# A joint scan of two recurrences: products in one scale, the rest term beside them in PSUM, one sum per evaluation, gate products spread over four gaps

**Profile.** One profiled execution on the slowest core, in us unless ns is written; L12 is line 12 of the kernel. 1 busy time (PEld: TensorE's weight loads), 2 busy tenths in 40 slices (PEclk: granted clock), 3 DMA queues, 4 the chain that ended last, 5 costly groups with the idle time before them and its releaser, 6 DMA issues. The chain is left out here.

```text
span 5079.0 us, 196645 instructions
## 1 busy us (share of the span) xinstructions
PE 4805.2 (95%) x83680; PEld 3823.3 (75%) x83680; DVE 2818.9 (56%) x16413; ACT 1521.6 (30%) x6006; POOL 298.5 (6%) x867
## 2 busy tenths in 40 slices
PE   9999989799999999999997599999999999999999
PEld 4335654599999999999997587889999999444444
DVE  3210020489999999989988735675554332344421
ACT  1101111234444444444443322233322222233320
POOL 1010010001011111111111100000000000000000
PEclk7899989655555555555555599999989999999999
DMA  2202430000000000000001000023320000100000
GB/s 82 108 31 86 164 126 17 15 4 5 5 5 5 5 5 5 5 5 5 5 5 53 3 20 1 2 85 99 90 91 3 3 2 3 47 8 8 9 7 33
DMA packets 52290, 159.57 MB, mean 31 GB/s; under 512 B 13873, under 2 KB 14001, under 8 KB 46272
## 3 DMA queue, kind: packets, MB, share of 16 engines
q1 hardware_dynamic: 45408, 130.70, 7.7%
q0 software_dynamic: 3712, 12.29, 0.7%
q10 hardware_dynamic: 2304, 4.20, 0.2%
HBM read 129.63 MB, written 17.17 MB: 29 GB/s over the span
## 5 line engine op out<-in xcount | busy, mean ns | idle before, releaser
L628 PE MATMUL k_ps<-k_hl,k_wlo 128*128 128x8 f16 x16384 | 606.5, 169 | 137.7 <-ACT k_hl L704 136.8
L628 PEld LDWEIGHTS k_ps<-k_hl,k_wlo 128*128 128x128 f16 x16384 | 532.6, 105 | 173.9 <-ACT k_hl L704 155.6
L632 PE MATMUL k_ps<-k_hl,k_whi 128*128 128x16 f16 x16384 | 588.3, 174 | 4.2 <-DVE k_lz L832 4.2
L632 PEld LDWEIGHTS k_ps<-k_hl,k_whi 128*128 128x128 f16 x16384 | 516.1, 104 | 5.5 <-DVE k_lz L832 5.5
L628 PE MATMUL g_ps<-g_hl,g_wlo 128*128 128x8 f16 x12288 | 436.6, 168 | 37.4 <-DVE g_hl L782 32.4
L632 PE MATMUL g_ps<-g_hl,g_whi 128*128 128x16 f16 x12288 | 441.5, 174 | 0.3 <-DVE g_hl L746 0.3
L628 PEld LDWEIGHTS g_ps<-g_hl,g_wlo 128*128 128x128 f16 x12288 | 387.1, 104 | 43.3 <-DVE g_hl L782 37.5
L704 ACT ACTIVATE k_hl<-k_q 128x32 f16<-128x32 f32 x768 | 176.5, 230 | 742.9 <-DVE k_q L739 742.9
L632 PEld LDWEIGHTS g_ps<-g_hl,g_whi 128*128 128x128 f16 x12288 | 387.1, 104 | 0.5 <-DVE g_hl L746 0.5
L1461 DVE TENSOR_REDUCE t_NM<-t_ps 128x1 f32<-128x512 f32 x256 | 165.0, 686 | 211.9 <-PE t_ps L1327 211.9
L1232 DVE TENSOR_TENSOR HQ<-p_ior,p_pm 128x2048 f32<-128x2048 f32 x61 | 139.4, 2290 | 216.9 <-PE p_sim L1051 216.9
(11 more groups left out here) (339 smaller groups left out, 8913.6 us busy)
## 6 DMA issues: line engine op xcount, KB each, us to landing
GRZ<-expert_places SPq DMA_DIRECT2D x64, 512.0 KB, 4.9
wm<-in_w_dram SPq DMA_DIRECT2D x4, 2816.0 KB, 10.5
GRZ<-in_w_dram SPq DMA_DIRECT2D x4, 2816.0 KB, 10.4
m_w<-in_w2a_dram SPq DMA_DIRECT2D x8, 1280.0 KB, 12.6
GRZ<-in_ue_dram SPq DMA_DIRECT2D x8, 1024.0 KB, 8.0
GRZ<-in_x_nat_dram SPq DMA_DIRECT2D x4, 1024.0 KB, 10.4
XT<-in_xT_dram SPq DMA_DIRECT2D x1, 4096.0 KB, 27.4
expert_rows<-wm SPq DMA_DIRECT2D x1, 4096.0 KB, 16.9
```

Of the source, the lines that this page charges most:

```text
L628: T.matmul(P[:,j,1,:],lo[:,kc,(m0+j)*128:(m0+j+1)*128],x[:,kc,0,:],start=(j==0 and kc==0),stop=False,skip_group_check=True)
L632: i=T.matmul(P[:,j,:,:],hi[:,kc,(m0+j)*128:(m0+j+1)*128],x[:,kc,:,:],start=False,stop=kc==KC-1,skip_group_check=True)
```

**Starting point.**

| What | Value |
|---|---|
| median of 3 runs | 5077.66 us (5077.62 to 5078.98) |
| span of the profiled execution | 5079.0 us |
| PE busy | 4805.2 us (95%), 83680 matmuls |
| DVE busy | 2818.9 us (56%) |
| ACT busy | 1521.6 us (30%) |
| POOL busy | 298.5 us (6%) |
| 1200 to 1400 us: PE, DVE, ACT busy, granted clock | 194.93, 180.67, 82.92 us, 0.50 |
| 2800 to 2900 us: PE, DVE, ACT busy, granted clock | 58.02, 76.76, 30.84 us, 0.50 |

**Reference program.**

```python
# layer 1, mixing: one step
h_r,h_z,h_n = split(h @ W_hh + b_hh)
r = sigmoid(i_r + h_r); z = sigmoid(i_z + h_z)
n = tanh(i_n + r*h_n)
h = (1-z)*n + z*h
# layer 2, mixing: one evaluation, four to a step
dq = q - q**3/3 - p + drive + tanh(q) @ coupling.T + bias
dp = EPSILON*(q + ALPHA - BETA*p)
# step: q + DT/6*(dq1+2*dq2+2*dq3+dq4), p likewise, both clipped to +-20
```

**Change tried.** Every quantity of the integration is kept in the scale of the products' partial sums (1/US, with the step's weight folded into the scale of tanh and square), so that both partial sums and the rest term can be added without factors. `total` writes the rest term into PSUM next to the two sums, and `end` is one `tensor_reduce` over three columns. The bias of the n gate is stored in PSUM once and summed in the same way. tanh writes its fp16 result to a tile of its own, and ScalarE then writes the copy of it scaled by S for the high products. The gate products are issued in pieces of one block of rows: 6, 7, 7 and 4 of the 24 blocks in the four gaps. The update gate's last block of products moves behind the fourth evaluation, and its argument, sigmoid and the new state into the first evaluation of the next step. In `retrieve_experts` one activation takes the scale of its input as a factor.

```diff
-        psk=[c.enter_context(nc.psum_tensor(f'k_ps{i}',[128,512],F32)) for i in range(2)]
+        psk=c.enter_context(nc.psum_tensor('k_ps',[128,1024],F32))
+        kat=[(448,480,512),(576,768,384)]
+        kpart=lambda k,s: psk[:,kat[k%2][s]:kat[k%2][s]+32]
+        ksum=lambda k: psk[:,448:544].rearrange('p (s x) -> p x s',s=3) if k%2==0 else psk[:,384:960].rearrange('p (s x) -> p x s',s=3)[:,0:32,:]
...
             def evaluate(t,k):
                 e.wait_ge(k_hi,t*4+k+1)
-                group(psk[k%2],clo,chi,kl,0,k_lo,t*4+k+1,k_mm)
+                for j in range(KC): products_low(kout[k%2],clo,kx,0,j)
+                e.wait_ge(k_hS,t*4+k+1)
+                e.wait_ge(k_lo,t*4+k+1)
+                for j in range(KC): i=products_high(kout[k%2],chi,kl,0,j)
+                i.then_inc(k_mm,1)
...
-                evaluate(t,0); gate(s,N_)
-                evaluate(t,1); gate(s,R_)
-                evaluate(t,2); gate(s,Z_)
-                evaluate(t,3); experts(s)
+                evaluate(t,0)
+                gate_low(s,R_,0,4); gate_low(s,N_,0,2)
+                evaluate(t,1)
+                gate_low(s,N_,2,4); gate_high(s,R_,0,4); gate_high(s,N_,0,1)
+                evaluate(t,2)
+                gate_high(s,N_,1,4); gate_low(s,Z_,0,4)
+                evaluate(t,3)
+                gate_high(s,Z_,0,4); experts(s)
...
-                    A.activation(kl[:,:,0,:],m4(src),ACT.Tanh).then_inc(k_hi,1)
-                    A.activation(Tt[:],src,ACT.Tanh).then_inc(k_t,1)
+                    A.activation(kx[:],m4(src),ACT.Tanh,scale=uq[k]).then_inc(k_hi,1)
+                    A.activation(Tt[:],src,ACT.Tanh,scale=uq[k]).then_inc(k_t,1)
+                    e.wait_ge(k_hi,t*4+k+1)
+                    A.activation(kl[:,:,0,:],kx[:],ACT.Copy,scale=S).then_inc(k_hS,1)
                     if k==0: e.wait_ge(k_q0,t+1)
-                    A.activation(sq[:],q[:,k,:],ACT.Square).then_inc(k_sq,1)
+                    A.activation(sq[:],q[:,k,:],ACT.Square,scale=uq[k]).then_inc(k_sq,1)
                     if k==0:
-                        A.activation(AQ[:,0,:],q[:,0,:],ACT.Copy,scale=h*a*EPS-1).then_inc(k_aq,1)
+                        if t>0: sig_z(s-1)
+                        A.activation(AQ[:,0,:],q[:,0,:],ACT.Copy,scale=(h*a*EPS-1)/6).then_inc(k_aq,1)
...
-                    else: tanh_n(s); sig_z(s)
+                    else: tanh_n(s)
...
             def total(t,k,base,n_base):
                 ch.after(max(at['g'],n_base))
-                at['S']=ch.did(stt(Sk[:],g[:],-cs[k]/3,base))
+                stt(kpart(k,2),g[:],cg[k],base).then_inc(k_S,1)
             def end(t,k):
-                P=view(psk[k%2])
                 e.wait_ge(k_mm,t*4+k+1)
-                ch.after(at['S'])
-                n_v=ch.did(stt(m4(v[:]),P[:,1],cs[k]*US,m4(Sk[:])))
-                ch.after(n_v)
-                stt(m4(qn[:] if k==3 else q[:,k+1,:]),P[:,0],cs[k]/SW,m4(v[:])).then_inc(k_q,1)
+                e.wait_ge(k_S,t*4+k+1)
+                V.tensor_reduce(qn[:] if k==3 else q[:,k+1,:],ksum(k),AX.X,ALU.add).then_inc(k_q,1)
...
             for t in range(NT):
                 s=t+LEAD
-                if t>0: upd(s-1)
+                e.wait_ge(k_q0,t+1)
+                n_G=ch.did(stt(G0[:],p[:],-BETA*6/h,q[:,0,:]))
+                e.wait_ge(k_u,t+1)
+                n_Q=ch.did(stt(Q[:,0,:],q[:,0,:],1/3,E0[:]))
+                if t>0: pre(s-1,Z_)
                 low_part(t,0)
-                if t>0: state_half(s-1)
+                if t>0: arg(s-1,Z_)
                 cubic(t,0)
...
+                ch.after(max(n_G,n_Q))
+                n_Q1=ch.did(stt(Q[:,1,:],G0[:],-a*EPS*h/6,Q[:,0,:]))
                 total(t,0,Q[:,0,:],n_Q)
+                if t>0: upd(s-1); state_half(s-1); state_full(s-1)
+                end(t,0)
```

More of the change, by code:

```diff
@@ L581, in scan @@
         c0=sb('s_c0',[128,32]); warm=sb('s_warm',[128,32])
-        hl=sb('g_hl',[128,KC,2,NB],F16); HS=sb('g_HS',[128,2,KC,TL,NB])
-        b1=sb('g_b1',[128,32]); hn=sb('g_hn',[128,32]); a1=sb('g_a1',[128,2,32]); ar_=sb('g_ar',[128,32]); az=sb('g_az',[128,32])
-        rg=sb('g_r',[128,32]); zg=sb('g_z',[128,32]); tq=sb('g_t',[128,32]); w=sb('g_w',[128,32]); n=sb('g_n',[128,32]); dd=sb('g_d',[128,32]); mm_=sb('g_m',[128,32]); hS=sb('g_hS',[128,32])
+        hx=sb('g_hx',[128,KC,NB],F16); hl=sb('g_hl',[128,KC,2,NB],F16); HS=sb('g_HS',[128,2,KC,TL,NB])
@@ L587, in scan @@
+        hn=sb('g_hn',[128,32]); a1=sb('g_a1',[128,2,32]); ar_=sb('g_ar',[128,32]); az=sb('g_az',[128,32])
+        rg=sb('g_r',[128,32]); zg=sb('g_z',[128,32]); tq=sb('g_t',[128,32]); w=sb('g_w',[128,32]); n=sb('g_n',[128,32]); dd=sb('g_d',[128,32]); mm_=sb('g_m',[128,32])
         wb=wm[:,0:2048].rearrange('p (d n) -> p d n',d=4); bb=sb('l_bb',[128,4]); ar=wm[:,2048:2592].rearrange('p (d n) -> p d n',d=4); bw=wm[:,2592:3104]
         io=sb('l_io',[128,8]); io16=sb('l_io16',[128,128]); mx=sb('l_mx',[128,1]); mk=sb('l_mk',[128,8]); ix=sb('l_ix',[128,1]); ht=sb('l_ht',[128,128]); hm=sb('l_hm',[128,128])
-        kl=sb('k_hl',[128,KC,2,NB],F16); Tt=sb('k_T',[128,32]); lz=sb('k_lz',[128,1]); sq=sb('k_sq',[128,32])
@@ L591, in scan @@
-        q=sb('k_q',[128,4,32]); qn=sb('k_qn',[128,32]); p=sb('k_p',[128,32]); pn=sb('k_pn',[128,32]); g=sb('k_g',[128,32]); Sk=sb('k_S',[128,32]); v=sb('k_v',[128,32])
+        kx=sb('k_hx',[128,KC,NB],F16); kl=sb('k_hl',[128,KC,2,NB],F16); Tt=sb('k_T',[128,32]); lz=sb('k_lz',[128,1]); sq=sb('k_sq',[128,32])
+        q=sb('k_q',[128,4,32]); qn=sb('k_qn',[128,32]); p=sb('k_p',[128,32]); pn=sb('k_pn',[128,32]); g=sb('k_g',[128,32]);
         Q=sb('k_Q',[128,3,32]); K2=sb('k_K2',[128,32]); X=sb('k_X',[128,4,32]); W=sb('k_W',[128,3,32])
-        bi=sb('k_bias',[128,32]); D=sb('k_D',[128,32]); E0=sb('k_E0',[128,32]); G0=sb('k_G0',[128,32]); AQ=sb('k_AQ',[128,2,32]); AP=sb('k_AP',[128,32]); B0=sb('k_B',[128,2,32])
@@ L594, in scan @@
-        psk=[c.enter_context(nc.psum_tensor(f'k_ps{i}',[128,512],F32)) for i in range(2)]
+        bi=sb('k_bias',[128,32]); D=sb('k_D',[128,32]); Ds=sb('k_Ds',[128,32]); E0=sb('k_E0',[128,32]); G0=sb('k_G0',[128,32]); AQ=sb('k_AQ',[128,2,32]); AP=sb('k_AP',[128,32]); B0=sb('k_B',[128,2,32])
+        psk=c.enter_context(nc.psum_tensor('k_ps',[128,1024],F32))
+        kat=[(448,480,512),(576,768,384)]
+        kpart=lambda k,s: psk[:,kat[k%2][s]:kat[k%2][s]+32]
+        ksum=lambda k: psk[:,448:544].rearrange('p (s x) -> p x s',s=3) if k%2==0 else psk[:,384:960].rearrange('p (s x) -> p x s',s=3)[:,0:32,:]
@@ L600, in scan @@
         l_h=sem('l_h'); l_ht=sem('l_ht'); l_tr=sem('l_tr'); l_hm=sem('l_hm'); l_o=sem('l_o'); l_x=sem('l_x')
-        k_q=sem('k_q'); k_q0=sem('k_q0'); k_hi=sem('k_hi'); k_t=sem('k_tanh'); k_sq=sem('k_sq'); k_lo=sem('k_lo'); k_mm=sem('k_mm'); k_p=sem('k_p'); k_u=sem('k_u'); k_out=sem('k_out'); k_D=sem('k_D'); k_aq=sem('k_aq'); k_ap=sem('k_ap'); s_d=sem('dve')
+        k_q=sem('k_q'); k_q0=sem('k_q0'); k_hi=sem('k_hi'); k_t=sem('k_tanh'); k_sq=sem('k_sq'); k_hS=sem('k_hS'); k_lo=sem('k_lo'); k_mm=sem('k_mm'); k_p=sem('k_p'); k_u=sem('k_u'); k_out=sem('k_out'); k_D=sem('k_D'); k_Ds=sem('k_Ds'); k_S=sem('k_S'); k_aq=sem('k_aq'); k_ap=sem('k_ap'); s_d=sem('dve')
         m4=lambda x: x.rearrange('p (m b) -> p m b',m=KC)
-        view=lambda P: P[:,0:64].rearrange('p (m s b) -> p s m b',m=KC,s=2)
+        parts=lambda P: P[:,0:96].rearrange('p (s x) -> p x s',s=3)
         R_,Z_,N_=range(3)
@@ L606, in scan @@
         kap=a*EPS*BETA
-        cs=[a,a,h,h/6]
         e2=h*h*EPS/6
@@ L610, in scan @@
         cG=6-6*kap+4*kap**2-2*kap**3
-        cC=-2/3+e2*(1-kap); cD=-e2*(1-kap+kap**2)
+        cC=-2/3+e2*(1-kap)-2.0**-24; cD=-e2*(1-kap+kap**2)
+        uq=[US*h/6,US*a,US*a,US*h]
+        cg=[-h/18,-a/3,-a/3,-h/3]
         b=c.enter_context(nc.Block())
@@ L623, in _ @@
         def _(e):
[L624 to L633, removed]
@@ L634, in gate, with products_low, products_high @@
-            def gate(s,x):
-                if s>=NT: return
-                if x==N_: e.wait_ge(g_hi,s+1)
-                group(psg[x],wlo,whi,hl,x*4,g_lo,s+1,g_mm[x])
+            def products_low(P,lo,x,m0,j):
+                for kc in range(KC):
+                    T.matmul(P[:,1,j*NB:(j+1)*NB],lo[:,kc,(m0+j)*128:(m0+j+1)*128],x[:,kc,:],start=(j==0 and kc==0),stop=False,skip_group_check=True)
+            def products_high(P,hi,x,m0,j):
+                for kc in range(KC):
+                    i=T.matmul(P[:,:,j*NB:(j+1)*NB],hi[:,kc,(m0+j)*128:(m0+j+1)*128],x[:,kc,:,:],start=False,stop=kc==KC-1,skip_group_check=True)
+                return i
@@ new lines, in _, with gate_low, gate_high @@
+            gsum=lambda x: psg[x][:,0:64].rearrange('p (s x) -> p s x',s=2)
+            kout=[psk[:,448:512].rearrange('p (s x) -> p s x',s=2),psk[:,576:960].rearrange('p (s x) -> p s x',s=2)[:,:,0:32]]
+            def gate_low(s,x,j0,j1):
+                if s>=NT: return
+                if x==R_ and j0==0: e.wait_ge(g_hi,s+1)
```

(109 more changed lines are left out.)

**After the run.** Change in run time: -0.28%.

The changed kernel takes 5065.3 us (median of 12 runs, 5052.23 to 5075.62), the kernel before 5078.8 us in the same rounds (12 runs, 5061.8 to 5084.86). The ratio is 0.9972, with a 95% interval of 0.996 to 0.9983: about 14 us are saved, where 120 were forecast.

What follows compares the result with a forecast made beforehand. A chain of waits in the joint scan was taken as the bound. Savings of 95 us in 227 joint steps, 20 in 29 steps without gates and some 5 in 29 gate-only steps make 120: about 4955 us, range 4890 to 5020.

Steps and rivals of the forecast that it cites:

- the 16 gate products after the fourth evaluation "fit easily": Joint scan, gap behind the fourth evaluation: 16 gate matmuls take 0.42 us, against about 0.75 us left in the gap.
- The forecast's own way to the slower side: First evaluations: state chain holds VectorE and TensorE 0.6 us longer, 136 us, about 5090 us; slower by over 0.2%: chance 0.07.
- A chain of waits, not any engine's total work, sets the time: Joint scan: the loop of four evaluations, 1.82 us each, sets the step; taking out 96 gate matmuls hardly shortens it.
- The forecast of 6.95 us for the average step: Joint steps: 2.0 + 3 x 1.65 = 6.95 us each, saving 227 x 0.42 = 95 us.
- The saving by the sum: Each evaluation but the first: one sum, 0.245 us, replaces operations of 0.42 us, saving about 0.17 us: 1.65 instead of 1.82.
- Those 29 steps: Scan steps without gates, 7.29 us each before: 4 x 0.17 us saved per step, 20 us in all.
- The additional copy on ScalarE: In the evaluations: it hides behind 16 low products; no time was counted for it.
- The average of 7.37 us per joint step, taken as the basis: Joint scan before the change: 227 steps with gates take about 7.37 us each, from which 0.42 us was to be saved.
- The first evaluation was counted as 2.0 us: Joint steps: argument, sigmoid, multiplication and new state, about 0.23 us each, run ahead of its sum; no gain there.
- The other three were counted as 1.65 us: Joint steps, second to fourth evaluation: about 0.17 us saved in each, 1.65 us instead of 1.82.
- The 29 gate-only steps were to save 5 us: Steps of gates alone: some 5 us saved in all.

**Why the prediction was wrong.**

**The main cause.** The change holds two parts of opposite sign. The one sum with its common scale, and what goes with them, is worth about 1.5%: with this part kept and the gate work back in its old places, the kernel took 5006.93 us, 0.9847 of the kernel before. The new spread of the gate products, with the operations of VectorE and ScalarE that moved with it, gives 1.25 percentage points of that back, so that the whole change came to 0.9972. In the traces the joint steps (the 227 in which both recurrences run) took (2719.8 - 1046.5)/227 = 7.37 us on average before, (2702.3 - 1033.4)/227 = 7.35 after, and (2654.4 - 1033.5)/227 = 7.14 with the old places, each counted from the first evaluation to the last gate's low products. The spread without the sum was not tried.

**That the 16 gate products after the fourth evaluation "fit easily": this step failed.** The gap behind the fourth evaluation was empty of gates, but not empty: in 12 of 16 joint steps it held two fp32 products of layer 1's feed-forward stage, 1.00 us of TensorE or a little more. In 8 of the 12 these are its base products, the only ones that were taken out or moved in a run. With the update gate's 16 products ahead of them, the next evaluation started 0.88 us after its tanh had begun, where 0.29 us is what the steps without fp32 products need. The first evaluation then took 2.25 us instead of 1.88, and the step 7.30 instead of 7.03. With the base products left out, these 8 steps fell to 7.04 us, the 4 with other fp32 products stayed where they were, and the kernel took 0.9895 of the time before, 30 us less than the changed kernel by the medians (31.6 us less within the scan, by the traces). With one of the two moved behind the first evaluation, where TensorE waits 0.16 us for the GRU state, they held up the second evaluation instead (2.05 us), and the time stayed at 0.9975.

The forecast's own way to the slower side was the GRU's state chain, which would hold up every first evaluation and give 5090 us. The measured 5065.3 us lies nearer to that than to the forecast, but for another reason: with the base products left out and the state chain unchanged, the first evaluation fell to 1.88 us.

TensorE served its matmuls in the order of the program here: the evaluation's tanh was complete at 1355.91 us and its weights were loaded from 1356.35 on, but its first matmul came at 1356.56, behind the fp32 products. The Trainium skill says the same, TensorE: Matmul & The Clock Gate, section Step-by-step: what each phase is for: "The MATMULs themselves stay in program order"; only weight loads are pulled ahead. The trace agrees, with these 0.21 us between the first weight load and the first matmul.

**"A chain of waits, not any engine's total work, sets the time": true before, no longer in every step after.** Before, steps with base products and steps without fp32 products took the same 7.27 us, so TensorE had room. Once the chain was shorter, it had little: with the gates in their old places, a step with base products took 7.01 us, of which TensorE's own matmuls fill 6.95, and one without fp32 products 6.89. The forecast of 6.95 us for the average step never compared the shortened step with TensorE's work in it. In the changed kernel the total alone does not set the 7.30 us of such a step either; the order of the matmuls does.

**The saving by the sum was sized well.** Two dependent operations became one sum over 96 elements. It was estimated at 0.245 us and measured at 0.250 to 0.257; an evaluation was to save 0.17 us and saved 0.16 in the steps without gates (1.79 or 1.80 to 1.63 or 1.64), the first of a step 0.10. Those 29 steps gave 15.3 us, where 20 were forecast. The additional copy on ScalarE did stay hidden, as forecast: in an evaluation without gates it ended at 2830.57 us, and the high products came at 2830.81, 0.45 us after the low ones, whose 16 matmuls take 0.43.

**The other terms.** The average of 7.37 us per joint step, taken as the basis, contains steps that are longer for other reasons; a typical step took 7.27, so even the steps that nothing else disturbs gained 0.24 us, not 0.42. The first evaluation was counted as 2.0 us, for the GRU state's operations now in it; without fp32 products it took 1.88, so that worry was priced a little high. The other three were counted as 1.65 us and took 1.75, 1.71 and 1.69. By the medians over the steps without fp32 products, the second starts 0.41 us after its tanh instead of 0.29, behind the gate products on TensorE. In the third the low half of the operand is late (0.53 us between the first low and the first high products instead of 0.45), and in the fourth the sum starts 0.11 us behind the products instead of 0.04. The 29 gate-only steps were to save 5 us and took 1.6 us longer (130.4 us against 128.8; in the old order, with the rest of the change kept, they took 1033.5 - 907.5 = 126.0).

The joint step was forecast at 6.95 us and measured at 7.35. As an estimate from the typical steps, 0.08 of these 0.40 us are the undisturbed step (7.03), and 0.21 the fp32 products (0.27 to 0.35 us in 12 of 16 steps). The remaining 0.11 are steps that are longer for other reasons, in the kernel before as well.

**What the spread costs where no fp32 products stand.** Such steps take 7.03 us with the spread and 6.89 with the old places. The first evaluation is 0.20 us longer (1.88 against 1.68), the fourth 0.10 shorter (1.69 against 1.79). The trace shows two things in the first evaluation: the low half of its operand was written late by VectorE, so that 0.61 us pass between the first low and the first high products (1386.24 to 1386.85) where 16 products take 0.43, and the sum stood right behind the new GRU state in VectorE's order. With the old places the first took 0.50 us instead of 0.61 and the sum started 0.04 us behind the products instead of 0.13 (medians), so 0.11 of the 0.20 us lie in the one and 0.09 in the other. No run took back one of them alone. By the typical steps, the spread costs 0.14 us in 4 of 16 steps, 0.29 (7.30 - 7.01) in the 8 with base products and about 0.23 in the 4 with other fp32 products: 8 + 33 + 13 = 54 us, somewhat more than the 48 us by which the joint steps of the two traces differ (1668.9 against 1620.9).

**What to carry to other kernels.**

Before work is moved into an idle gap, read what else the program puts into that gap in any of its steps, not only in the step that the timeline happened to show: twelve of 16 steps had 1.00 us of TensorE's work there. When a chain of waits is shortened, add up each engine's own work per step; it is the next limit, and a wait that is seen on a full engine (0.16 us here) is no room if what follows it is due. And time the two halves of a change apart: with one alone the kernel gained 1.5%, and the other took most of it back.

**What the runs showed of the hardware.**

A sum over 32 x 3 elements in PSUM took 0.257 us, where one operation on 32 elements took 0.19: the fixed part is the larger. As an estimate from two sums of PSUM, from 96 elements (257 ns) to 512 (686 ns) an element costs 429/416 = 1.03 ns, which leaves 257 - 99 = 158 ns per instruction. That is why one sum of three times the elements beats two dependent operations, which took 0.23 + 0.19 = 0.42 us. The Trainium skill, VectorE: DVE Perf Modes, section The TRN2 errata — SBUF-src ops pay a fixed extra latency per instruction, counts 120 cycles and one more per element for an operation from PSUM, at 0.96 GHz. By an estimate from that figure a sum of 96 elements takes 225 ns; the trace shows 250 to 257, and the measurement decides.

Low and high fp16 products of 8 and 16 columns took the same time: 16 of 8 columns 0.43 us, 16 of 16 columns 0.42 (1352.81 to 1353.24 to 1353.66 with the gates in their old places). Two fp32 products of 128 columns took 1.00 us, as much as 37 of them. The granted clock was 0.50, which is 1.2 GHz, in every stretch read between 1040 and 2900 us, before and after.
